# The second layer's search starts between the maxima: passes, copies, additions and mask lists moved in a fused graph kernel

## The chip, the core and the metric

The kernel runs on one core of a Trainium2 chip. The core has five engines with instruction queues of their own: TensorE (matmuls and transposes through it), VectorE, ScalarE, GpSimd and SyncE, which here issues the transfers. They share an on-chip memory (SBUF) and the banks that matmuls write (PSUM), and order each other by semaphores. The metric is the device time of one execution in microseconds (us); lower is better.

## The reference, cut to what matters

Four graph layers follow each other on 1354 nodes with 512 features, each of the form `x = x + layer(relu(layernorm(x)), adj)`. The change touches the third and the fourth; in the counting of the kernel's semaphores and of this text, the third layer has two steps, which are called layer 0 and layer 1 of the search below.

```
def _adj_from_feats(Xa, W1, W2, W3):          # third layer, called twice (s = 0, 1)
    logits = (Xa @ W1) @ W2 @ (Xa @ W3).T
    order = argsort(-logits, axis=1)
    probs = softmax(logits sorted by order, axis=1)
    k_i = sum(cumsum(probs) < 0.9, axis=1) + 1     # smallest set with 90% of the mass
    keep the first k_i of each row, the rest -inf; return softmax(masked, axis=1)
for s in range(2):
    A = _adj_from_feats(Xa, W1, W2, W3)
    Xf = R @ Xf                                    # R: adjacency with rows normalised
    Xa = A @ Xa
    Z = Z + (Xf @ U1s[s] + Xa @ U2s[s])
return layernorm(X + Z) * gamma + beta
...
# fourth layer: graph attention, 8 heads of 64
e = leaky_relu(e_src[:, :, None] + e_dst[:, None, :], 0.2)
e = where(adj[None] > 0, e, -9e15)
h = elu(softmax(e, axis=-1) @ Wh)                  # then four dense layers
```

## The kernel before

Nodes are cut into 11 tiles of 128 rows ("rows" 0 to 10 below are such tiles). Everything stays in SBUF; each engine has its program written out by hand, so the order on an engine is the order of the code, and nothing reorders it.

**The search.** The top 90% of a row is found without sorting. E holds exp(logit - maximum); a threshold in each row is found by halving: 24 rounds of "sum of the entries above mid, is it at least 0.9 of the total". VectorE does this for rows 2 to 8 (`OWN_ROWS`): `halve` issues for each round seven passes (line 1143, one instruction over 1354 columns with a sum) and two small steps (lines 1151, 1154). ScalarE does it for rows 0, 1 and then 9, 10 (`LEAD_ROWS`), two rows side by side in 48 trials each: line 592 and line 600 are the two passes of a trial, GpSimd does two small steps (469, 470), line 608 (`judge`) gives the verdict, line 613 moves the threshold. A trial with its steps is called a slot; 96 slots make the search of one layer. `visit_first` and `visit_second` put other work of ScalarE behind given slots, by the lists `TURNED`, `SCALED`, `XA_TURNED`, `SCORES`, `P_SCALED`, `P_TURNED`, `XU_KEPT`, `G2_KEPT` and the number `WA_KEPT`.

**How a search starts.** `logits` on TensorE (line 1600) writes the logits of a tile into one of two groups of three banks; `row_max` on VectorE (line 1133) takes the maximum; `softmax` on ScalarE (line 580) writes the exponentials to E, and `stage_q` (line 571) stages the operand of the tile after the next. The order of tiles is `LOGIT_ROWS`: 2 to 8, then 0, 1, 9, 10. VectorE takes eight maxima, then begins round 0, with the last three maxima between its passes. Its passes write a scratch region: in round 0 in SBUF, later alternately in SBUF and in the PSUM banks that the logits used.

**Additions.** While the search runs, TensorE forms R @ Xf tile by tile (line 1464). VectorE adds each product (`add_p3`, line 1179, in layer 0; `add_p4`, line 1185, in layer 1) behind the round that `P_ADDED` names; the product of tile t+2 waits for the addition of tile t. In layer 1 an addition also waits for ScalarE's copy `keep_xu` (line 686).

**Selection.** After round 15 VectorE waits for the verdicts of ScalarE's first pair (`end_lead`, line 961 the first instruction behind the wait) and selects rows 0 and 1 (`select`, lines 1250 to 1264, some 10 us for a row); after round 23 it selects rows 2 to 8, then 9 and 10. A value 15.5 in `P_ADDED` is an addition between the selections of rows 0 and 1. The selected tile is turned by TensorE (`turn_pt`, line 1614), copied by ScalarE (`turned`, line 659; for rows 5 to 10 of layer 0 `turned_late`, line 646, behind `scale_p`, line 638), and used in the attention product (line 1709). The selected tiles lie in two buffers, so `select` of row t waits until row t-2 is turned. In layer 1 VectorE adds the attention product of row t-2 behind the selection of row t (`add_attention`, line 1191). `masks` on ScalarE (lines 760, 764) prepares the fourth layer's masks behind the second search.

**Heads.** For each head and each of 11 tiles, VectorE forms a tile T (line 1427) from a high row in SBUF and a low row in PSUM, GpSimd adds the mask (line 483), except for the tiles in `BY_VECTOR`, where VectorE does (line 1432); ScalarE takes the exponential (line 870), TensorE multiplies (line 1807). Even heads give VectorE tiles 3 and 9, odd heads 2, 5 and 9. From head 2 on, VectorE also inverts the sums in even heads (line 1395), and in odd heads divides (line 1400) and finishes the ELU (line 1419). `keep_low` on ScalarE (line 903) copies the next head's low row behind tile 8.

## Time and profile before

| | us |
|---|---|
| runs of the kernel | 1699.08, 1699.82, 1700.38 |
| median | 1699.82 |
| the profiled execution | 1699.65 |
| its span, from first to last instruction | 1697.6 |
| VectorE busy | 1430.1 |
| TensorE busy (matmuls) | 1385.6 |
| ScalarE busy | 1111.5 |
| GpSimd busy | 640.1 |

The profiled execution took 2.05 us more than its span. The engines overlap, so the busy times don't add up; what matters in a stage is which engine the others wait for. In the rows further down the first column of a timeline is the start in us from the span's start, the second the duration, then engine, line and operation, output and input with their sizes, and in brackets how long the engine was idle ahead of it and who ended that.

### The profile page before, as it was taken

Reading aid. Unit: us, or ns where it says so; the run is one execution under the profiler, and the core shown is the slowest. Engines: PE = TensorE matmul, PEld = TensorE weight load, DVE = VectorE, ACT = ScalarE, POOL = GpSimd, SP = SyncE. Lnnn points to the kernel's source line nnn. Section 1 sums busy time; section 2 is a strip of 40 time slices with the busy share of each in tenths; the row PEclk is TensorE's granted clock in tenths of the full one; section 3 lists DMA queues with packets and bytes.
Section 4 is the critical chain, followed back from the end, with each engine's and each line's share of the span. In section 5 each row is a group of like instructions: output and inputs, shape, how many; then the busy total and the mean of one; then the engine's idle time right before and its main releaser. Section 6 shows DMA issues by size and latency. Waiting matters only on the chain.

```text
span 1697.6 us, 13526 instructions
## 1 busy us (share of the span) xinstructions
PE 1385.6 (82%) x4001; PEld 673.2 (40%) x4001; DVE 1430.1 (84%) x2116; ACT 1111.5 (65%) x1751; POOL 640.1 (38%) x489
## 2 busy tenths in 40 slices
PE   6999999987999860577799999769899106998998
PEld 3444444543444330354344444334464003444443
DVE  6654657459989999995998999999988999888874
ACT  3301214359999999954799999998637104777762
POOL 0000002204446546500355666652000007999950
PEclk9999999998999975798999999879988557999999
DMA  7702232010012100000201111301205011112201
GB/s 286 262 0 69 102 118 86 18 68 1 0 52 68 34 1 0 1 0 1 84 1 35 51 35 35 136 22 69 85 35 203 33 67 46 55 63 69 57 31 65
DMA packets 30032, 103.69 MB, mean 61 GB/s; under 512 B 4961, under 2 KB 5857, under 8 KB 29833
## 3 DMA queue, kind: packets, MB, share of 16 engines
q1 hardware_dynamic: 29960, 102.86, 17.4%
q8 instruction: 30, 0.49, 0.1%
q14 instruction: 42, 0.34, 0.1%
HBM read 96.99 MB, written 5.86 MB: 61 GB/s over the span
## 4 chain that ended last, share of the span: by engine, by line
DVE 44%; PE 29%; issue 10%; POOL 9%; ACT 7%; DMA 0%; SPq 0%; DVEq 0%; ACTq 0%; POOLq 0%
DVE arena L1143 10%; DVE ps L1143 10%; POOL arena L483 9%; DVE arena L1344 7%; PE ps L1464 7%; PE ps L1491 5%; PE ps L1538 4%; DVE ps L1257 3%; PE ps L1709 2%; PE ps L1508 2%; DVE arena L1250 2%; DVE arena L1259 2%; DVE arena L1261 2%; DVE arena L1254 2%; PE ps L1600 2%
## 5 line engine op out<-in xcount | busy, mean ns | idle before, releaser
L1464 PE MATMUL ps<-arena 128*128 128x512 f32 x858 | 377.4, 596 | 15.6 <-ACT arena L670 11.0
L1143 DVE SCALAR_TENSOR_TENSOR arena<-arena 128x1354 bf16<-128x1354 f32 x176 | 285.2, 1623 | 0.6
L592 ACT ACTIVATE arena<-arena 128x1354 bf16<-128x1354 f32 x192 | 273.5, 1424 | 9.8 <-POOL arena L463 3.9
L469 POOL TENSOR_SCALAR arena<-arena 128x1 f32<-128x1 f32 x192 | 168.4, 877 | 278.7 <-ACT arena L592 277.1
L600 ACT ACTIVATE arena<-arena 128x1354 bf16<-128x1354 f32 x192 | 270.8, 1410 | 0.0
L1143 DVE SCALAR_TENSOR_TENSOR ps<-arena 128x1354 f32<-128x1354 f32 x160 | 260.9, 1631 | 0.4
L483 POOL TENSOR_TENSOR arena<-arena 128x1354 f32<-128x1354 f32 x68 | 219.8, 3266 | 96.1 <-DVE arena L1427 96.1
L1464 PEld LDWEIGHTS ps<-arena 128*128 128x128 f32 x858 | 163.2, 191 | 218.1 <-issue 200.0
L470 POOL TENSOR_SCALAR arena<-arena 128x1 f32<-128x1 f32 x192 | 224.9, 1171 | 18.6
L1807 PE MATMUL ps<-arena 128*128 128x512 f32 x528 | 209.8, 557 | 21.0 <-ACT arena L888 14.0
L1560 PE MATMUL ps<-arena 128*128 128x512 f32 (+2 forms) x568 | 190.6, 488 | 14.6 <-ACT arena L678 12.5
L1709 PE MATMUL ps<-arena 128*128 128x512 f32 x352 | 167.9, 628 | 19.0 <-ACT arena L659 16.6
L870 ACT ACTIVATE arena<-arena 128x1354 f32<-128x1354 f32 x88 | 123.3, 1420 | 58.3 <-POOL arena L483 57.1
L1427 DVE SCALAR_TENSOR_TENSOR arena<-arena,ps 128x1354 f32<-128x1354 f32 x88 | 138.7, 1617 | 23.3 <-ACT arena L870 14.1
L1807 PEld LDWEIGHTS ps<-arena 128*128 128x128 f32 x528 | 101.6, 195 | 129.1 <-issue 89.6
L1560 PEld LDWEIGHTS ps<-arena 128*128 128x128 f32 x568 | 98.9, 203 | 105.5 <-issue 88.9
L445 POOL TENSOR_TENSOR arena<-arena 128x512 f32<-128x512 f32 x11 | 19.7, 1792 | 319.1 <-ACT arena L527 319.1
L1614 PE MATMUL ps<-arena 128*128 128x128 f32 x242 | 37.9, 316 | 102.2 <-DVE arena L1261 67.6
L1344 DVE CUSTOM_DVE_ANT_0 arena<-arena 128x1354 bf16<-128x1354 f32 x77 | 115.3, 1566 | 0.0
L1709 PEld LDWEIGHTS ps<-arena 128*128 128x128 f32 x352 | 68.7, 203 | 100.6 <-issue 80.7
L1491 PE MATMUL ps<-arena 128*128 128x512 f32 x176 | 77.7, 604 | 9.0 <-DVE arena L960 9.0
L1538 PE MATMUL ps<-arena 128*128 128x512 bf16 x363 | 81.5, 383 | 0.0
(198 smaller groups left out, 1811.9 us busy)
## 6 DMA issues: line engine op xcount, KB each, us to landing
arena<-adjT_blocks SPq DMA_DIRECT2D x44, 704.0 KB, 4.1
arena<-score_rows SPq DMA_DIRECT2D x23, 677.0 KB, 4.2
arena<-adj_rows SPq DMA_DIRECT2D x22, 704.0 KB, 4.3
arena<-adjT_rows SPq DMA_DIRECT2D x22, 704.0 KB, 5.5
arena<-L_gnn_U SPq DMA_DIRECT2D x4, 1024.0 KB, 9.6
x_spill<-arena SPq DMA_DIRECT2D x1, 2816.0 KB, 9.1
arena<-x_spill SPq DMA_DIRECT2D x1, 2816.0 KB, 11.1
arena<-x SPq DMA_DIRECT2D x1, 2048.0 KB, 10.9
```

What stands on the lines that cost most here:

```text
L469: step(e.tensor_scalar(ge[:, c], signs[:, c], float(N), mid[:, c], ALU.add, ALU.mult))
L470: e.tensor_scalar(Fm[:, c], ge[:, c], 0.5, tau[:, c], ALU.mult, ALU.add).then_inc(S["tally"], 1)
L483: e.tensor_tensor(out=TP[k % 4], in0=TP[k % 4], in1=maskT[:, k, 0:N], op=ALU.add).then_inc(S["t_masked"], 1)
L592: e.activation(ACT_SCRATCH[0], E[:, t, :], ACT.Sign, bias=mid[:, t:t + 1], accum_out=signs[:, t:t + 1]).then_inc(S["act_sum"], 1)
L600: e.activation(ACT_SCRATCH[1], E[:, t, :], ACT.Relu, bias=mid[:, t:t + 1], accum_out=bound[:, t:t + 1]).then_inc(S["act_sum"], 1)
L1143: e.scalar_tensor_tensor(out=scratch[passes[0] % 2], in0=E[:, t, :], scalar=mid[:, t:t + 1], in1=E[:, t, :], op0=ALU.is_gt, op1=ALU.mult, ...
L1344: e.tensor_tensor_reduce(out=junk[steps[0] % len(junk)][:, 0:last - first], in0=row[:, first:last], in1=mneg[:, t, first:last], scale=1.0, ...
L1464: last = e.matmul(acc, lhs[:, k, :], rhs[:, k, :], start=(k == 0), stop=(k == NT - 1 and not last_open))
L1491: last = e.matmul(bank(t), Smat[:, k, t * P:(t + 1) * P], F[1][:, k, :], start=(k == 0), stop=(k == NT - 1))
L1560: last = e.matmul(acc, turned[:, c, :], weights[:, c, :], start=(c == 0), stop=(c == DC - 1))
L1709: last = e.matmul(bank(6 + b), STk[b][:, k, :], (F[1], F[3])[s][:, k, :], start=(k == 0), stop=(k == NT - 1))
L1807: last = e.matmul(head_bank(h, c)[:, 0:z - a], WS[b][:, k, :], PP[k % 4][:, a:z], start=(k == 0), stop=(k == NT - 1))
```

## The change

- VectorE takes two maxima (`ROWS_AT_START`), then alternates: pass of round 0 on a row, maximum of the tile two further on. The last two maxima stand in round 1, behind its second and fourth pass (`MAXIMA_BESIDE`). In round 0 each pass waits for its own row's exponential; the threshold's target `tau` is computed behind the passes. Rounds 0 and 1 both write their scratch in SBUF, and the wait for all exponentials stands ahead of round 2.
- ScalarE's copies in the search of layer 0 stand three slots earlier; what followed the search (scaling of row 6, copies of row 4) moves into slots 93 to 95. In layer 1 the copies move by one to three slots.
- VectorE's additions stand a round later, mostly. In layer 0 seven of eleven and in layer 1 all eleven change places; a value such as 21.5 (above 16) now means "behind the fourth pass of round 22".
- ScalarE's mask copies behind the second search are regrouped (one, three, three, four in place of four, three, three, one).
- The heads' lists `BY_VECTOR` are exchanged, and `keep_low` comes behind tile 7.

```diff
-ROWS_AT_START = len(OWN_ROWS) + 1
+ROWS_AT_START = 2
...
-    BY_VECTOR = ((3, 9), (2, 5, 9)) * (HEADS // 2)
+    BY_VECTOR = ((2, 5, 9), (3, 9)) * (HEADS // 2)
...
-    TURNED = ([61, 64, 86, 89, 92], [75, 78, 87, 90, 93, 95])
+    TURNED = ([58, 61, 83, 86, 89], [74, 77, 84, 87, 90, 93])
...
-    WA_KEPT = 84
+    WA_KEPT = 82
...
-    P_ADDED = ([8, 9, 10, 11, 12, 13, 14, 15, 15, 16, 16], [7, 8, 10, 11, 13, 14, 15.5, 16, 17, 19, 20])
+    P_ADDED = ([9, 10, 11, 12, 13, 14, 14, 15, 15.5, 16, 16], [8, 10, 11, 13, 14, 15.5, 16, 17, 19, 20, 21.5])
...
+    MAXIMA_BESIDE = {(0, j): j + ROWS_AT_START for j in range(len(OWN_ROWS))} | {(1, 1): 9, (1, 3): 10}
...
-            masks(0, 4)
+            masks(0, 1)
             turned(1, 6)
             root_of(4, 0)
+            masks(1, 4)
+            turned(1, 7)
             masks(4, 7)
-            turned(1, 7)
-            masks(7, 10)
...
-            masks(10, NT)
+            masks(7, NT)
...
-                    if k == 8 and h < HEADS - 1:
+                    if k == 7 and h < HEADS - 1:
                         keep_low(h + 1)
...
+            def halve(s, r):
+
+                rows, cs, started = OWN_ROWS, OWN_COLUMNS, passes[0]
                 for j, t in enumerate(rows):
+                    if r == 0:
+                        e.wait_ge(S["exp_done"], NT * s + j + 1)
...
+                    scratch = (OWN_SCRATCH if r >= 2 else FIRST_SCRATCH)[passes[0] % 2]
...
+                    if (r, j) in MAXIMA_BESIDE:
+                        row_max(s, MAXIMA_BESIDE[r, j])
+                    if r > FIRST_PICK and j == 3 and r - 0.5 in P_ADDED[s]:
+                        (add_p3, add_p4)[s](P_ADDED[s].index(r - 0.5))
+                if r == 0:
+                    link(ts(tau[:, cs], Zs[:, cs], P_TOP, None, ALU.mult))
...
+                    if r == 2:
                         e.wait_ge(S["exp_done"], NT * (s + 1))
+                    halve(s, r)
```

VectorE at the start of the search of layer 0, before: L1133 is a maximum, L1143 a pass, L960 a small step of the round, and the semaphores that a row waits for stand in brackets.

```order
L1133 TENSOR_REDUCE arena<-ps 128x1 [waits logits] x8
L960 TENSOR_SCALAR arena<-arena 128x7 [waits exp_done]
L1161 MEMSET arena 128x7 [waits link]
L1143 SCALAR_TENSOR_TENSOR arena<-arena 128x1354 [waits link]
L960 TENSOR_SCALAR arena<-arena 128x7
L1133 TENSOR_REDUCE arena<-ps 128x1 [waits logits]
L1143 SCALAR_TENSOR_TENSOR arena<-arena 128x1354
L1143 SCALAR_TENSOR_TENSOR arena<-arena 128x1354 [waits search_e]
L1133 TENSOR_REDUCE arena<-ps 128x1 [waits logits]
```

The same place in the changed kernel, where L1131 is a maximum, L1144 a pass and L958 the small step.

```order
L1289 MEMSET arena 128x7
L1131 TENSOR_REDUCE arena<-ps 128x1 [waits logits,link]
L1131 TENSOR_REDUCE arena<-ps 128x1 [waits logits]
L1144 SCALAR_TENSOR_TENSOR arena<-arena 128x1354 [waits exp_done]
L958 TENSOR_SCALAR arena<-arena 128x7
L1131 TENSOR_REDUCE arena<-ps 128x1 [waits logits]
L1144 SCALAR_TENSOR_TENSOR arena<-arena 128x1354 [waits exp_done]
L1131 TENSOR_REDUCE arena<-ps 128x1 [waits logits]
L1144 SCALAR_TENSOR_TENSOR arena<-arena 128x1354 [waits search_e,exp_done]
```

The passes of round 0 moved from behind the eighth maximum to between the maxima, each with a wait for its exponential.

ScalarE at the end of the search of layer 0, before: L670 copies row 3, L608 is the verdict of a trial, L600 a pass of it, L646 the copy of row 5, L666 the scaling of row 4, L638 that of row 6, L674 a copy of scores.

```order
L670 ACTIVATE arena<-ps 128x512 [waits xa_turned]
L608 ACTIVATE arena<-arena 128x1 [waits act_sum,tally]
L600 ACTIVATE arena<-arena 128x1354 [waits act_sum]
L674 ACTIVATE arena<-ps 128x128 [waits qk2_done]
L646 ACTIVATE arena<-ps 128x1408 [waits att_done,pt_turned]
L608 ACTIVATE arena<-arena 128x1 [waits act_sum,tally]
L666 ACTIVATE arena<-ps,arena 128x512 [waits xa_turned,rk_ready,att_done]
L638 ACTIVATE arena<-arena 128x1354 [waits rk_ready,keep_ready]
```

The same steps in the changed kernel: L648 is the copy of row 5, L668 and L640 the scalings of rows 4 and 6, L676 a copy of scores, L610, L602, L615 and L594 the steps of a trial.

```order
L648 ACTIVATE arena<-ps 128x1408 [waits att_done,pt_turned]
L610 ACTIVATE arena<-arena 128x1 [waits act_sum,tally]
L602 ACTIVATE arena<-arena 128x1354 [waits act_sum]
L615 ACTIVATE arena<-arena 128x1 [waits verdict]
L594 ACTIVATE arena<-arena 128x1354 [waits act_sum,lead_moved]
L668 ACTIVATE arena<-ps,arena 128x512 [waits xa_turned,rk_ready,att_done]
L676 ACTIVATE arena<-ps 128x128 [waits qk2_done]
L640 ACTIVATE arena<-arena 128x1354 [waits rk_ready,keep_ready]
```

The copy of row 5 and both scalings moved ahead of the search's last trials, two of which follow these rows.

## Rows read from the trace of the kernel before

**Rows 1.** The page, part 1: busy time, share of the span, instructions.

```profile
PE 1385.6 (82%) x4001; PEld 673.2 (40%) x4001; DVE 1430.1 (84%) x2116; ACT 1111.5 (65%) x1751; POOL 640.1 (38%) x489
```

**Rows 2.** Timeline of VectorE, start of the search of layer 0.

```profile
352.85 1.57 DVE L1133 TENSOR_REDUCE arena<-ps 128x1 f32<-128x1354 f32 x1 [2.21 <-PE ps L1600]
...
375.56 1.56 DVE L1133 TENSOR_REDUCE arena<-ps 128x1 f32<-128x1354 f32 x1
377.04 1.62 DVE L1143 SCALAR_TENSOR_TENSOR arena<-arena 128x1354 bf16<-128x1354 f32 x1
...
385.24 1.63 DVE L1143 SCALAR_TENSOR_TENSOR arena<-arena 128x1354 bf16<-128x1354 f32 x1
...
396.68 1.64 DVE L1143 SCALAR_TENSOR_TENSOR ps<-arena 128x1354 f32<-128x1354 f32 x1
```

**Rows 3.** Chain that ended last, same stretch: start, duration, engine and line.

```profile
346.81 1.58 DVE arena L1133
...
348.41 1.48 ACT arena L580 x2
...
349.91 0.32 ACT arena L571
```

**Rows 4.** Timeline of ScalarE, the last exponential of layer 0.

```profile
381.74 1.39 ACT L580 ACTIVATE arena<-ps,arena 128x1354 f32<-128x1354 f32 x1 [3.10 <-DVE arena L1133]
```

**Rows 5.** Timelines of VectorE and ScalarE: first addition, verdict, layer 0.

```profile
483.44 0.75 DVE L1179 SCALAR_TENSOR_TENSOR arena<-ps,arena 128x512 f32<-128x512 f32 x1 [6.38 <-PE ps L1475]
...
556.37 0.29 ACT L608 ACTIVATE arena<-arena 128x1 f32<-128x1 f32 x1 [0.24 <-POOL arena L470]
...
569.77 0.16 DVE L961 TENSOR_SCALAR arena<-arena 128x2 f32<-128x2 f32 x1
```

**Rows 6.** Timeline of VectorE, start of the selection of row 7, layer 0.

```profile
733.97 1.63 DVE L1250 SCALAR_TENSOR_TENSOR arena<-arena 128x1354 f32<-128x1354 f32 x1 [0.16 <-PE ps L1614]
```

**Rows 7.** Timelines of VectorE and ScalarE: first additions, verdict, layer 1.

```profile
905.26 0.75 DVE L1185 SCALAR_TENSOR_TENSOR arena<-ps,arena 128x512 f32<-128x512 f32 x1 [1.64 <-ACT arena L686]
...
922.91 0.75 DVE L1185 SCALAR_TENSOR_TENSOR arena<-ps,arena 128x512 f32<-128x512 f32 x1 [5.52 <-ACT arena L686]
...
996.98 0.29 ACT L608 ACTIVATE arena<-arena 128x1 f32<-128x1 f32 x1
...
1006.55 0.17 DVE L961 TENSOR_SCALAR arena<-arena 128x2 f32<-128x2 f32 x1
```

**Rows 8.** Timelines behind layer 1's verdict: additions, turned tiles, attention products.

```profile
1087.24 0.75 DVE L1185 SCALAR_TENSOR_TENSOR arena<-ps,arena 128x512 f32<-128x512 f32 x1
...
1091.98 1.43 ACT L592 ACTIVATE arena<-arena 128x1354 bf16<-128x1354 f32 x1
...
1095.31 1.43 ACT L592 ACTIVATE arena<-arena 128x1354 bf16<-128x1354 f32 x1
...
1096.73 1.32 ACT L659 ACTIVATE arena<-ps 128x1408 f32<-128x1408 f32 x1
...
1132.61 2.58 PE L1614 MATMUL ps<-arena 128*128 128x128 f32 x11 [9.00 <-issue]
1140.70 7.98 PE L1709 MATMUL ps<-arena 128*128 128x512 f32 x12 [5.51 <-ACT arena L659]
...
1149.72 9.61 PE L1709 MATMUL ps<-arena 128*128 128x512 f32 x22
...
1155.36 0.75 DVE L1191 SCALAR_TENSOR_TENSOR arena<-ps,arena 128x512 f32<-128x512 f32 x1
```

**Rows 9.** Heads: GpSimd's group of additions, head 2's additions, starts of heads 3 and 4.

```profile
L483 POOL TENSOR_TENSOR arena<-arena 128x1354 f32<-128x1354 f32 x68 | 219.8, 3266 | 96.1 <-DVE arena L1427 96.1
...
1466.53 27.20 POOL L483 TENSOR_TENSOR arena<-arena 128x1354 f32<-128x1354 f32 x9 [0.40 <-DVE arena L1427]
...
1492.42 3.16 DVE L1427 SCALAR_TENSOR_TENSOR arena<-arena,ps 128x1354 f32<-128x1354 f32 x2 [1.31 <-ACT ps L903]
...
1522.25 7.77 DVE L1427 SCALAR_TENSOR_TENSOR arena<-arena,ps 128x1354 f32<-128x1354 f32 x5 [1.31 <-ACT ps L903]
```

More of the change, by code:

```diff
@@ L259, in col @@
         return c[:, bass.ds(t, 1)]
[L261 to L266 removed]
+    TURNED = ([58, 61, 83, 86, 89], [74, 77, 84, 87, 90, 93])
+    SCALED = [62, 66, 87, 90, 93]
+    XA_TURNED = [63, 85, 88, 91, 94]
+    SCORES = [65, 87, 90, 93, 95]
+    P_SCALED = [90, 93]
+    P_TURNED = [92]
     Y_KEPT = 27
@@ L1135, in _ @@
             passes, mids = [0], [0]
-            def halve(rows, r, scratch=OWN_SCRATCH, beside={}):
-                own, cs, before = len(rows), slice(rows[0], rows[-1] + 1), passes[0]
+            def halve(s, r):
+                rows, cs, started = OWN_ROWS, OWN_COLUMNS, passes[0]
                 for j, t in enumerate(rows):
+                    if r == 0:
+                        e.wait_ge(S["exp_done"], NT * s + j + 1)
                     if passes[0] >= 2:
                         e.wait_ge(S["search_e"], passes[0] - 1)
-                    e.scalar_tensor_tensor(out=scratch[passes[0] % 2], in0=E[:, t, :], scalar=mid[:, t:t + 1], in1=E[:, t, :],
+                    scratch = (OWN_SCRATCH if r >= 2 else FIRST_SCRATCH)[passes[0] % 2]
+                    e.scalar_tensor_tensor(out=scratch, in0=E[:, t, :], scalar=mid[:, t:t + 1], in1=E[:, t, :],
                                            op0=ALU.is_gt, op1=ALU.mult, accum_out=Fm[:, t:t + 1]).then_inc(S["search_e"], 1)
@@ L1147, in halve @@
                         ts(base[:, cs], mid[:, cs], width(r + 1), None, ALU.subtract).then_inc(S["search_s"], 1)
-                    if j in beside:
-                        row_max(*beside[j])
-                e.wait_ge(S["search_e"], before + own)
+                    if (r, j) in MAXIMA_BESIDE:
[4 more added lines that the diff above has]
+                    link(ts(tau[:, cs], Zs[:, cs], P_TOP, None, ALU.mult))
+                e.wait_ge(S["search_e"], started + len(rows))
                 e.tensor_tensor(out=ge[:, cs], in0=Fm[:, cs], in1=tau[:, cs], op=ALU.is_ge).then_inc(S["search_s"], 1)
@@ L1156, in halve @@
                 e.wait_ge(S["own_mid"], mids[0])
-            def begin_own(rows):
-                cs = slice(rows[0], rows[-1] + 1)
-                link(ts(tau[:, cs], Zs[:, cs], P_TOP, None, ALU.mult))
-                link(e.memset(mid[:, cs], 0.5))
             def end_own(rows):
```

17 lines of the change are left out of this document (2 added, 15 removed).

## The prediction

> **What bounds the kernel now.** I read the shares of the page first [rows 1]: VectorE is busy for 84% of the span and TensorE for 82%, so neither alone explains the time; the stage does. In both searches of the second layer VectorE runs one pass after another and the other engines wait for it. Its idle time there lies at known places, and I read those: the start of a search [rows 2, 3], the additions of the adjacency product [rows 5, 7], and the place where VectorE asks for ScalarE's verdicts [rows 5, 7]. Then I read the second search's tail, where TensorE's attention products and VectorE's selection run side by side [rows 8], and last the heads, where GpSimd works without a pause [rows 9].
>
> The start of a search is a ring over two banks: maximum, exponential, staging, three logits matmuls, next maximum of the same bank. The chain shows one turn: maximum at 346.81, exponential at 348.41, staging at 349.91, then the matmuls [rows 3], next maximum at 352.85 [rows 2]: 6.04 us for two rows, of which VectorE uses 3.1. The rest is idle, until the first pass comes behind the eighth maximum.
>
> **The change, part by part.**
>
> *Passes between the maxima.* Where before a maximum and a pass already stand in a row, they take 375.56 to 377.04 for the maximum, 1.48 us, and the pass behind it some 1.55 (seven passes of a round with its small steps take 396.68 - 385.24 = 11.44) [rows 2]. So maximum plus pass is 3.04 us, against 3.02 that the ring gives. A pass needs its row's exponential, which is done 1.60 + 1.50 = 3.10 us after that row's maximum starts [rows 3]; VectorE reaches the pass behind the next row's maximum, 3.04 + 1.48 = 4.5 us after, so it finds it done. By this the maxima start at 352.85, 355.89, 358.92 and so on by 3.03; the ninth at 371.0, and round 0 ends at 373.15. In round 1 the last two maxima cost 1.48 each: round 1 ends at 373.15 + 11.4 + 3.0 = 387.5, against 396.68 before [rows 2]. **VectorE gains 9.2 us in each search.** The last maximum starts at 380.9, its exponential at 382.5, against 381.74 before [rows 4]: **ScalarE's search, and the products paced by it, start 0.8 us later.**
>
> *Layer 0, additions and verdict.* Before, VectorE waited 6.38 us for the first product, at 483.44 [rows 5]. Now the first addition stands a round later; VectorE reaches it at 477.06 + 11.44 - 9.2 = 479.3 and the product comes at 483.44 + 0.8, a wait of 4.9: 1.5 us less. One addition (0.67) leaves the part ahead of the first selection, and one costs a wait of 0.4. So VectorE asks for the verdicts at 569.77 - 9.2 - 1.5 - 0.7 + 0.4 = 558.8; ScalarE gives them at 556.37 + 0.3 + 0.8 = 557.4 [rows 5]. No wait, by 1.4 us. With the moved addition paid back, the rest of layer 0 lies **10.3 us earlier**. ScalarE's copies move by three slots of 1095.31 - 1091.98 = 3.33 us [rows 8], together 10.0, its clock by the same 10.3 once it waits for the first turned tile, so they stay in step with VectorE.
>
> *The copies' tail.* Three slots of search now come behind copies that stood behind the whole search. I walked ScalarE's queue with the durations of the trace, in the times of before: the copy of row 5 ends at 736.3, the scaling of row 6 at 741.8, so row 6 is turned at 743.2; VectorE needs that for row 8, which starts ten us after row 7's 733.97 [rows 6], at 743.9. Row 7 is turned at 753.1, needed at 754.4. Both fit, by 0.7 and 1.3 us; the last rows then wait for VectorE as before. Hidden, therefore; without that cover the loss is the excess of these two, estimated at up to 2 us.
>
> *Layer 1, until the verdict.* Everything starts 10.3 earlier, ScalarE's search 10.3 - 0.8 = 9.5 earlier. VectorE gains 9.2 again; its waits of 1.64 and 5.52 for kept copies [rows 7] shrink to 0.1, since these additions come one or two rounds later; an addition (0.67) moves behind. It would ask at 1006.55 - 10.3 - 9.2 - 7.1 - 0.7 = 979.3. But the last verdict of the first pair is ScalarE's, at 996.98 + 0.29 - 9.5 = 987.8 [rows 7]. **VectorE waits there 8.4 us, where before it waited for nothing**; nothing else on VectorE's queue can pass it. It goes on at -18.8, and with the moved addition the selection of its own rows starts 18.1 us earlier.
>
> *Layer 1, behind the verdict.* The last addition moves into the middle of round 22. It ended at 1088.0 before [rows 8]; now VectorE is there at 1087.24 - 18.8 + 0.7 (one addition) + 11.5 (round 21) + 6.3 (four passes) = 1086.9 and ends at 1087.5, so TensorE's turning of the first tile starts only then, and ScalarE, which is at its slot 74 at 1096.73 - 3.33 - 9.5 = 1083.9, waits some 6 us in it, to 1090.25, against 1096.73 in slot 75 before [rows 8]. Its later slots are only 3.2 us earlier. The copy of row 2 stands in slot 84, which comes at 1126.2; TensorE then starts row 2's product at 1127.5, against 1140.70: -13.2. That product ended at 1154.1 (ten matmuls of the 22 in the row at 1149.72), 1.3 us ahead of VectorE's addition at 1155.36 [rows 8]. Now it ends at 1140.9 and VectorE, at -18.1, is there at 1137.3: **a wait of 3.7 us**, and from there -14.4. The next products are 10.65 us apart (22 matmuls in 9.61 and a turning), and VectorE's selections 11.4, so they stay ahead, by 0.8 at the nearest. The regrouped mask copies on ScalarE fill its waits; the estimate has the copy of row 9 late by 1.6 us, with 2.8 to spare on TensorE. End of the searches: **-14.4**.
>
> *The heads.* GpSimd's mask additions run 27.20 us for the nine of an even head; the odd head 3 takes 1522.25 - 1492.42 = 29.8 [rows 9]. The exchange puts three of VectorE's additions into the even heads, and leaves the odd ones, which also have a division and an ELU on VectorE, with two. GpSimd's additions seem to be held by VectorE's steps on two SBUF operands, two in head 2 and 26 in all (20 additions, 3 divisions, 3 ELU steps). With a for one addition alone and b for one hold, 9a + 2b = 27.20 and 68a + 26b = 219.8 [rows 9] give a = 2.73, b = 1.3. The change leaves all these counts, so only GpSimd's gaps can go, and the two that face a copy of the low row: that copy now comes one exponential earlier. Walking a pair gives 26.8 + 30.2 = 57.0 against 57.4 before, and 1.3 for the first pair: **-2.2** for the four pairs. From below the cost could be +2 (odd heads longer than 30.2), from above a gain of 6, all gaps gone. I take -2.2, nearest to the walk.
>
> The Trainium skill, page "SBUF — State Buffer", section "Who interferes with whom", says that a VectorE instruction with two SBUF inputs and a GpSimd instruction that reads SBUF exclude each other for a whole instruction, whichever starts first. The trace agrees, in GpSimd's additions of mean 3.27 us against the 2.73 worked out for one alone. By that rule exchanging lists between heads takes no blocked time away; by the view that odd heads merely carry too much VectorE work, the exchange would bring 29.8 - 27.2 = 2.6 for each of three odd heads, 7.8 us, and the end would be at 1677.
>
> *Sum.* -14.4 - 2.2 = -16.6 against the profiled execution's 1699.65 us: **1683**. The median of the runs, 1699.82, is 0.2 from it, which I neglect.
>
> **The rivals.**
>
> *Verdict not felt.* If ScalarE's search were done in time, VectorE would run through at 979.3, ScalarE would not wait in slot 74, TensorE would start row 2 at -19.5 and hold VectorE's addition at -20.7: with the heads -22.9, 1677. Against it: the verdict is one chain of 48 trials on ScalarE, paced by nothing that the change shortens. 5%.
>
> *Searches as forecast, heads no better or worse.* The copy of the low row gives GpSimd nothing, or the odd heads with nine additions of GpSimd lengthen: -14.4 or -12.4, 1685 to 1687. For it: the pair's gain is only 0.4 us in my walk. 22%.
>
> *The tail of layer 0 does not fit.* Rows 6 and 7 are turned late by 1 to 3 us, which VectorE's rows 8 and 9 pass on to layer 1: 1684 to 1686. For it: margins of 0.7 and 1.3. 13%.
>
> *Slower.* One mechanism: passes in the ring. If a pass had to wait for the exponential of the row whose maximum has just been taken, a row would cost 1.5 + 1.6 + 1.55 = 4.6 us instead of 3.04, on VectorE and on ScalarE alike. Eight rows in each of two searches give 16 x 1.6 = 25 us: 1683 + 25 = 1708. It decides from 16.6 / 16 = 1.04 us more for each row. Against it: the code's pass reads the row before last, whose exponential is done 1.4 us ahead. 3%.
>
> *The change does not do what it says* (the gain all eaten at the verdicts): ScalarE alone sets layer 0 and 1, -0.2 to +0.2%; 2%. It needs ScalarE to start several us later than computed.
>
> **How the numbers follow.** Forecast 55% at 1683 (1681 to 1684.5), the rivals as given. The range holds the forecast, the heads' and the tail's bounds below and the heads' gain above: 1677.5 to 1687.5. A measurement of this kernel tells about 0.2%, 3.4 us, from no change. Faster by more than that: all but the last two, 0.95; within 0.02; slower 0.03.
>
> **What would show it.** After: maxima some 3.04 us apart with a pass between each two, round 1 ending at 387.5; ScalarE's last exponential at 382.5; no wait at layer 0's verdict; a VectorE wait near 8 us at layer 1's; ScalarE waiting some 6 us for the first turned tile of layer 1; VectorE waiting 3 to 4 us at row 2's attention; head pairs of 57 us. The forecast is wrong if maximum and pass take over 3.3 us together, if VectorE waits between rows 7 and 9 of layer 0, or if a pair of heads takes over 57.5.

## The result, and the profile after

| kernel | median, us | runs | ratio to before | 95% interval |
|---|---|---|---|---|
| before | 1699.45 | 4 (1697.83 to 1700.38) | | |
| changed | 1684.67 | 4 (1682.45 to 1685.38) | 0.991 | 0.9897 to 0.9922 |

The change saves 14.8 us, 0.9%, and its interval stays clear of 1. The forecast was 1683 with a range of 1677.5 to 1687.5, so the time lies inside it, 1.7 above the forecast. The two profiled executions have spans of 1697.6 and 1682.6 us: 15.0 between them, where the sum had 16.6. All positions below are us from the start of a span. An offset, such as -11.7, is a position in the changed kernel less that in the kernel before. Line numbers of the changed kernel differ from those of the kernel before by up to three: VectorE's passes are L1144, its maxima L1131, GpSimd's additions L485, the turning of selected rows L1611.

The page, part 1, of the changed kernel, answers to [rows 1]. GpSimd's 18 us more of busy time lie in its small steps of the searches (per step 0.94 and 1.20 us on average, against 0.88 and 1.17 before), not in the heads, as the row on L485 below shows. Why these steps grew was not followed up:

```profile
PE 1389.8 (83%) x4001; PEld 676.7 (40%) x4001; DVE 1430.0 (85%) x2116; ACT 1111.1 (66%) x1751; POOL 658.1 (39%) x489
```

The timeline of VectorE at the start of layer 0's search, changed kernel, answers to [rows 2]. Columns: start, duration, engine, line, operation, output<-input, shapes, count, and in brackets the idle time ahead with what ended it.

```profile
358.66 1.56 DVE L1131 TENSOR_REDUCE arena<-ps 128x1 f32<-128x1354 f32 x1
...
360.14 1.62 DVE L1144 SCALAR_TENSOR_TENSOR arena<-arena 128x1354 bf16<-128x1354 f32 x1
...
361.68 1.56 DVE L1131 TENSOR_REDUCE arena<-ps 128x1 f32<-128x1354 f32 x1
...
370.76 1.57 DVE L1131 TENSOR_REDUCE arena<-ps 128x1 f32<-128x1354 f32 x1
...
387.23 1.65 DVE L1144 SCALAR_TENSOR_TENSOR ps<-arena 128x1354 f32<-128x1354 f32 x1
```

A maximum and a pass take 3.02 us with no idle time in brackets, where [rows 2] had 2.21 us of it. The ninth maximum starts at 370.76 and round 1 ends at 387.23 (forecast 371.0 and 387.5; before 396.68 for the end of round 1). Of these 9.45 us, 0.25 come from the execution itself, whose first maximum stands at 346.56 instead of 346.81; the change brings 9.2.

VectorE in layer 0, between the layers and in layer 1, changed kernel, answers to [rows 5, 6, 7, 8]:

```profile
482.21 0.75 DVE L1179 SCALAR_TENSOR_TENSOR arena<-ps,arena 128x512 f32<-128x512 f32 x1 [3.13 <-PE ps L1472]
...
557.02 0.17 DVE L959 TENSOR_SCALAR arena<-arena 128x2 f32<-128x2 f32 x1 [0.20 <-ACT arena L610]
...
722.61 1.63 DVE L1250 SCALAR_TENSOR_TENSOR arena<-arena 128x1354 f32<-128x1354 f32 x1 [0.57 <-PE ps L1611]
...
744.23 1.63 DVE L1250 SCALAR_TENSOR_TENSOR arena<-arena 128x1354 f32<-128x1354 f32 x1 [1.18 <-PE ps L1611]
...
777.07 1.57 DVE L1131 TENSOR_REDUCE arena<-ps 128x1 f32<-128x1354 f32 x1 [13.00 <-PE ps L1597]
...
990.41 0.17 DVE L959 TENSOR_SCALAR arena<-arena 128x2 f32<-128x2 f32 x1 [8.49 <-ACT arena L610]
...
1107.26 1.63 DVE L1250 SCALAR_TENSOR_TENSOR arena<-arena 128x1354 f32<-128x1354 f32 x1
...
1143.87 0.75 DVE L1191 SCALAR_TENSOR_TENSOR arena<-ps,arena 128x512 f32<-128x512 f32 x1 [4.01 <-PE ps L1706]
...
1268.24 1.04 DVE L1341 CUSTOM_DVE_ANT_0 arena<-ps,arena 128x842 bf16<-128x842 f32 x1 [3.66 <-PE ps L1660]
```

Read by their brackets, these rows are the ledger of the change. The first product is waited for 3.13 us instead of 6.38. Layer 0's verdict is met with 0.20 us of wait. Two selections of the tail, of rows 7 and 9, wait 0.57 and 1.18. Layer 1's first maximum waits 13.00 us, where before it waited 10.64. The verdict of layer 1 costs 8.49, row 2's addition 4.01. As offsets: the first selection of layer 0 -12.7, its own rows -11.7 at first and -10.2 at the last row selected; the first maximum of layer 1 -7.8; the selection of its own rows -15.6; the end of the searches -11.7; the end of the heads -15.0.

The other engines behind layer 1's verdict, changed kernel, answer to [rows 8]: TensorE turns the first tile and starts row 2's product; ScalarE copies the first tile and row 2's.

```profile
1090.18 2.61 PE L1611 MATMUL ps<-arena 128*128 128x128 f32 x11 [10.57 <-DVE arena L1185]
...
1130.21 8.13 PE L1706 MATMUL ps<-arena 128*128 128x512 f32 x12 [5.43 <-ACT arena L661]
```

```profile
1092.83 1.34 ACT L661 ACTIVATE arena<-ps 128x1408 f32<-128x1408 f32 x1 [6.41 <-PE ps L1611]
...
1128.83 1.32 ACT L661 ACTIVATE arena<-ps 128x1408 f32<-128x1408 f32 x1
```

This is the chain that the prediction described: VectorE's last addition lets TensorE turn the first tile, for which ScalarE waits 6.41 us in slot 74, and slot 84 brings row 2's copy at 1128.83.

GpSimd's additions of the heads, changed kernel, answer to [rows 9]: first their group, then the only three gaps of over 1 us behind the first head's start (of these three rows only the start and the gap matter; their length and count end with the stretch that was asked for).

```profile
L485 POOL TENSOR_TENSOR arena<-arena 128x1354 f32<-128x1354 f32 x68 | 219.7, 3268 | 94.0 <-DVE arena L1424 94.0
```

```profile
1466.46 9.47 POOL L485 TENSOR_TENSOR arena<-arena 128x1354 f32<-128x1354 f32 x3 [1.28 <-DVE arena L1424]
...
1523.30 4.02 POOL L485 TENSOR_TENSOR arena<-arena 128x1354 f32<-128x1354 f32 x1 [1.27 <-DVE arena L1424]
...
1580.13 20.30 POOL L485 TENSOR_TENSOR arena<-arena 128x1354 f32<-128x1354 f32 x6 [1.28 <-DVE arena L1424]
```

A pair of heads takes 1523.30 - 1466.46 = 56.84 us (forecast 57.0, before 57.4), and busy time is unchanged. The durations of the single additions say more than their sum, here of the kernel before (shortest, median and longest in ns, then first and last start):

```profile
L483 POOL TENSOR_TENSOR arena<-arena x68: 2748/2772/4112, 1411.6 to 1634.4; 128x1354 f32<-128x1354 f32 x68
```

There are two kinds and nothing between them: 42 additions take some 2.75 us and 26 take 4.0 to 4.1. These are the prediction's 26 holds and its fitted 2.73 and 2.73 + 1.3 us, now read from single rows. The counts are 42 and 26 in all twelve traces, wherever the additions stand.

### The profile page after: what moved, and what is told of

Read it like the earlier page. It is cut to its first block, busy times and chain, and to the rows that moved or that the text cites. A ratio compares the mean times of both kernels' runs of the same rounds, so it can differ in the third digit from the quotient of the medians.

```text
span 1682.6 us, 13543 instructions
## 1 busy us (share of the span) xinstructions
PE 1389.8 (83%) x4001; PEld 676.7 (40%) x4001; DVE 1430.0 (85%) x2116; ACT 1111.1 (66%) x1751; POOL 658.1 (39%) x489
## 4 chain that ended last, share of the span: by engine, by line
PE 36%; DVE 31%; issue 13%; POOL 11%; ACT 7%; DMA 0%; SPq 0%; ACTq 0%; DVEq 0%; POOLq 0%
POOL arena L485 10%; PE ps L1461 10%; DVE arena L1341 7%; DVE arena L1144 6%; DVE ps L1144 5%; PE ps L1488 5%; PE ps L1535 4%; PE ps L1706 3%; PE ps L1557 2%; DVE ps L1257 2%; PE ps L1505 2%; PE ps L1804 1%; DVE arena L1250 1%; DVE arena L1259 1%; DVE arena L1261 1%
## 5 line engine op out<-in xcount | busy, mean ns | idle before, releaser
L1461 PE MATMUL ps<-arena 128*128 128x512 f32 x858 | 376.8, 595 | 13.1 <-ACT arena L672 11.7
L1144 DVE SCALAR_TENSOR_TENSOR arena<-arena 128x1354 bf16<-128x1354 f32 x182 | 294.9, 1623 | 0.5
L471 POOL TENSOR_SCALAR arena<-arena 128x1 f32<-128x1 f32 x192 | 180.5, 940 | 271.6 <-ACT arena L594 270.2
L594 ACT ACTIVATE arena<-arena 128x1354 bf16<-128x1354 f32 x192 | 273.5, 1424 | 9.7 <-POOL arena L465 3.7
L602 ACT ACTIVATE arena<-arena 128x1354 bf16<-128x1354 f32 x192 | 270.8, 1411 | 0.0
L485 POOL TENSOR_TENSOR arena<-arena 128x1354 f32<-128x1354 f32 x68 | 219.7, 3268 | 94.0 <-DVE arena L1424 94.0
L1144 DVE SCALAR_TENSOR_TENSOR ps<-arena 128x1354 f32<-128x1354 f32 x154 | 251.2, 1631 | 0.7 <-DVE arena L1159 0.3
L472 POOL TENSOR_SCALAR arena<-arena 128x1 f32<-128x1 f32 x192 | 230.9, 1203 | 18.6
L1611 PE MATMUL ps<-arena 128*128 128x128 f32 x242 | 37.8, 316 | 91.8 <-DVE arena L1261 69.6
```

The source lines that it names most:

```text
L471: step(e.tensor_scalar(ge[:, c], signs[:, c], float(N), mid[:, c], ALU.add, ALU.mult))
L472: e.tensor_scalar(Fm[:, c], ge[:, c], 0.5, tau[:, c], ALU.mult, ALU.add).then_inc(S["tally"], 1)
L485: e.tensor_tensor(out=TP[k % 4], in0=TP[k % 4], in1=maskT[:, k, 0:N], op=ALU.add).then_inc(S["t_masked"], 1)
L594: e.activation(ACT_SCRATCH[0], E[:, t, :], ACT.Sign, bias=mid[:, t:t + 1], accum_out=signs[:, t:t + 1]).then_inc(S["act_sum"], 1)
L602: e.activation(ACT_SCRATCH[1], E[:, t, :], ACT.Relu, bias=mid[:, t:t + 1], accum_out=bound[:, t:t + 1]).then_inc(S["act_sum"], 1)
L1144: e.scalar_tensor_tensor(out=scratch, in0=E[:, t, :], scalar=mid[:, t:t + 1], in1=E[:, t, :], op0=ALU.is_gt, op1=ALU.mult, accum_out=Fm[:, ...
```

## The experiments

Ten kernels ran. Each has its own first profile; the whole search region can stand up to 3.0 us later from one profiled execution to the next, because the stage ahead of it does (first maximum between 346.18 and 349.14). Where places of two kernels are compared, the first maximum is subtracted, and this is said.

How far may a difference between two single traces be believed? Four kernels below are the same up to the end of the searches: the changed kernel and the three with edits in the heads alone. From the first maximum to the end of the searches they took 921.7, 921.5, 919.5 and 921.2 us; up to layer 1's first maximum 429.1 to 430.5 of it, and from there 490.4 to 491.2. So under some 2 us over both layers, or 1 us within layer 1, the traces tell nothing.

### Heads: which of their two edits brings the gain

Three runs keep everything ahead of the heads as in the changed kernel. The first has both edits of the heads undone, the second has only the copy of the low row back at its old place, the third only the lists.

```
-    BY_VECTOR = ((2, 5, 9), (3, 9)) * (HEADS // 2)      first and third run
+    BY_VECTOR = ((3, 9), (2, 5, 9)) * (HEADS // 2)
-                    if k == 7 and h < HEADS - 1:        first and second run
+                    if k == 8 and h < HEADS - 1:
```

> The changed kernel with the heads as before: lists of GpSimd and VectorE in their old places, the copy of the low row behind the ninth exponential again. Everything ahead of the heads is the changed kernel. Theory (the two parts add): the searches end at 1268.2 as in the changed kernel, GpSimd's additions of the heads take 226.8 us from first to last as before (223.5 in the changed kernel), so 1684.7 + 3.3 = 1688.0. Rival (the heads' gain needs nothing of its own, it came from the shifted start): 223.5 again and 1684.7. It also takes a second look at TensorE's granted clock between the layers: 2.4 us of the forecast were lost where products of the last rows ran at 1.2 GHz; if that place always falls there, layer 1's first maximum stands at 777.1 again, if not, at 774.7.

> The changed kernel, with the copy of the low row behind the ninth exponential as before; the exchanged lists stay. Theory 1 (the copy brings the gain, the exchange takes no blocked time away): GpSimd's additions of the heads take 226 to 227 us from first to last, some 1688. Theory 2 (the exchange brings it, by balance): 223.5 to 224.5, some 1685.

> The changed kernel with the old lists, and the copy of the low row behind the eighth exponential. Theory 1 (the copy brings the gain): GpSimd's gap of 0.4 us at the start of each head goes, 8 x 0.4 = 3 us, so 223.5 to 224.5 from first to last, some 1685. Theory 2 (the exchange brings it): 226 to 227, some 1688.

| lists | copy of the low row | GpSimd's additions, first to last, us | median of the runs, us |
|---|---|---|---|
| old | behind the ninth | 226.78 | 1686.15 |
| exchanged | behind the ninth | 226.44 | 1685.57 |
| old | behind the eighth | 223.83 | 1683.18 |
| exchanged | behind the eighth (the changed kernel) | 223.51 | 1684.67 |

The first three rows were run side by side, the changed kernel at another time. Of the three, every run of the third kernel (1682.50 to 1684.33) is faster than every run of the other two (1684.91 to 1688.02), by 3.0 and 2.4 us in the medians: the copy brings the gain. The traces give its size: the copy of the low row brings 2.95 us (226.78 to 223.83), the exchange 0.3, which is too little for the runs to show. Theory 1 of both runs holds, although all three medians lie some 2 us below the times expected. GpSimd's group in the three runs, in the order above:

```profile
L485 POOL TENSOR_TENSOR arena<-arena 128x1354 f32<-128x1354 f32 x68 | 219.8, 3269 | 97.0 <-DVE arena L1424 97.0
```

```profile
L485 POOL TENSOR_TENSOR arena<-arena 128x1354 f32<-128x1354 f32 x68 | 219.9, 3271 | 96.1 <-DVE arena L1424 96.1
```

```profile
L485 POOL TENSOR_TENSOR arena<-arena 128x1354 f32<-128x1354 f32 x68 | 219.6, 3265 | 94.4 <-DVE arena L1424 94.4
```

Busy time stays at 219.6 to 219.9 whichever head holds which additions; only the idle time ahead moves. The Trainium skill, page "SBUF — State Buffer", section "Who interferes with whom", says that a VectorE instruction with two SBUF inputs contends with a GpSimd instruction that reads SBUF. The rows agree: the blocked time goes by the number of holds, 26 in each kernel, and not by the head in which they stand. The view by balance, 7.8 us, is refuted by the second run.

The first run's searches ended at 1268.10, the changed kernel's at 1268.24: search and heads add, -11.7 and -3.3.

### The two parts of the searches, each alone

The kernel before with the passes between the maxima and nothing else; then the kernel before with all new places of additions, copies and masks, but with eight maxima ahead of the first pass. Both have the heads as before. The second is built from the changed kernel, so its passes of round 0 also keep the wait for their own exponential and the scratch in SBUF.

```
 the start alone: the changed kernel's halve and MAXIMA_BESIDE, with
     P_ADDED = ([8, 9, 10, 11, ...], [7, 8, 10, 11, ...]) and all of ScalarE's tables as before
 the places alone:
+ROWS_AT_START = 8
+    MAXIMA_BESIDE = {(0, 0): 8, (0, 2): 9, (0, 4): 10}
```

> The kernel before with one part of the change: passes of rounds 0 and 1 between the maxima. Additions, copies, masks and heads as before. Theory (the gain at the start must be let through by the additions' places): VectorE reaches the first addition at 477.06 - 9.2 = 467.9 and waits there for the product until 482 to 484, 14 to 16 us instead of 6.4, and in layer 1 the same 9 us more for the kept copies; nothing is left, 1698 to 1700. Rival (the start gives its 9.2 us in each search whatever the additions do): 1699.5 - 18.4 = 1681; or -9.2, if one of the layers lets it through: 1690.

> The kernel before with the other part of the change: copies, additions and masks at their new places, but eight maxima ahead of the first pass as before; heads as before. Theory (the two parts need each other): the wait of 6.4 us at the first product of layer 0 goes, and the 7.2 us at the kept copies of layer 1, so VectorE stands 13.5 us earlier behind layer 1's verdict, but its last addition comes some 3 us later than in the changed kernel, and with it the turned tiles: row 2's addition waits some 5 us and the searches end 8.5 us earlier than before, 1690 to 1691. Rival (the parts add): the new places bring only what is left when the start's 18.4 us are taken from the measured 11.7, nothing or less, 1699 or more.

The start alone gave 1701.96 (ratio 1.0017, 1.0007 to 1.0027), slightly slower than before and 2 us above the theory's range. The profiled execution, 1704.31, was the slowest of ten. Its first maximum stands 2.3 us later than in the profile before, and from there to the end of the searches it takes 1284.94 - 349.14 = 935.8 us against 1279.94 - 346.81 = 933.1: it is 1.3 us late at the first kept copy of layer 1, and waits 1.5 us more for a square root among the last rows. The gain of 9.2 us is there and is waited away, in both layers. VectorE of that run:

```profile
484.77 0.75 DVE L1183 SCALAR_TENSOR_TENSOR arena<-ps,arena 128x512 f32<-128x512 f32 x1 [14.58 <-PE ps L1476]
...
908.85 0.75 DVE L1189 SCALAR_TENSOR_TENSOR arena<-ps,arena 128x512 f32<-128x512 f32 x1 [12.99 <-ACT arena L688]
```

14.58 answers to 6.38 in [rows 5], 12.99 to 1.64 in [rows 7]. The theory's mechanism holds, with the 14 to 16 us of wait that it named.

The new places alone gave 1693.67 (0.9964, 0.9953 to 0.9975), 6.2 us better than the runs before on its chip, where 8.5 were expected. From the first maximum on, the searches end 5.8 us earlier than before (1275.89 - 348.53 = 927.4 against 933.1); most of what is missing to 8.5 is the clock between the layers, 2.4 us there too (below). Row 2's addition waits 3.60 us in this run, where 5 were expected. So the parts don't add: nothing and some 6 us make 11.5 together, counted from the first maximum. The start gives VectorE time, and the places decide whether it may keep it.

### ScalarE's copies of layer 0

```
-    TURNED = ([58, 61, 83, 86, 89], ...)
+    TURNED = ([61, 64, 86, 89, 92], ...)
     and SCALED, XA_TURNED, SCORES, P_SCALED, P_TURNED and their tail as before
```

> The changed kernel with layer 0's copies at the old slots (three slots, 10 us, later) and those of rows 4 and 6 behind the whole search again. Additions and starts stay. Theory (ScalarE's copies must move with VectorE, since VectorE's selections go two rows ahead at most): the first turned tile is copied at 605 instead of 594.9, VectorE waits for turned tiles in the selections, and layer 1's first maximum stands some 7 to 8 us later than 777.1, about where it stood before (784.9); 1691 to 1693. Rival (the selections have slack and only the tail of the last rows matters): under 3 us later, 1685 to 1688.

It ran in 1689.69 (0.9944), 5.0 us more than the changed kernel. The first copy stands at 605.05 instead of 594.9, VectorE's selections of rows 6 and 7 wait, and layer 1's first maximum stands at 783.70, 6.6 us later. VectorE of that run:

```profile
716.95 1.63 DVE L1254 SCALAR_TENSOR_TENSOR arena<-arena 128x1354 f32<-128x1354 f32 x1 [4.16 <-PE ps L1615]
...
730.21 1.63 DVE L1254 SCALAR_TENSOR_TENSOR arena<-arena 128x1354 f32<-128x1354 f32 x1 [3.32 <-PE ps L1615]
```

The theory's mechanism holds, with 6.6 us instead of 7 to 8: without the move of the copies most of layer 0's gain is lost in the selections. The median lies below the theory's 1691 to 1693; the profiled execution, 1691.59, was the slowest of the four.

### The mask copies behind ScalarE's search

```
-            masks(0, 1)
+            masks(0, 4)
             turned(1, 6)
             root_of(4, 0)
-            masks(1, 4)
-            turned(1, 7)
             masks(4, 7)
+            turned(1, 7)
+            masks(7, 10)
             turned(1, 8)
```

> The changed kernel with the mask copies behind ScalarE's search in the old groups (4, 3, 3 and 1 instead of 1, 3, 3 and 4). Theory: the groups fill ScalarE's waits, and in either order the copies of the turned tiles are in time for VectorE or nearly; the searches' end moves by 0 to +1.5 us, 1684.7 to 1686.2. Rival (the old groups hold row 6's copy behind four masks instead of one, 3 x 1.6 = 5 us, and VectorE waits for it): +3 to +5, 1688 to 1690.

1691.23 us (0.995, 0.9933 to 0.9967): 6.6 more than the changed kernel, outside both expectations. The rival had the cause, not the size: row 6's copy starts at 1181.60 instead of 1171.90. A mask copy is two instructions, 2.7 us together and not 1.6, which makes 8 us for three, and ScalarE waits 1.52 and 0.26 us between them for rows of the adjacency that SyncE's transfers bring. VectorE does not wait for row 6's copy itself but for the square root behind it:

```profile
1184.47 0.18 DVE L1210 RECIPROCAL arena<-arena 128x4 f32<-128x4 f32 x1 [4.59 <-ACT arena L496]
...
1239.61 0.18 DVE L1210 RECIPROCAL arena<-arena 128x3 f32<-128x3 f32 x1 [2.28 <-ACT arena L496]
```

4.59 + 2.28 = 6.9, and the searches end 6.8 later (1275.07 against 1268.24). In the kernel before the same groups cost nothing: there VectorE came to this square root at 1191.33, and row 6's copy, which stands ahead of it on ScalarE, was made at 1185.3. Here VectorE is ready 11.5 us earlier, and the copy, at 1181.6, only 3.7. The prediction gave the regrouping no price. It is worth more than half of the 11.7 us that the searches gained.

### Layer 1's verdict: does the wait of 8.5 us cost anything?

VectorE asks one round later; the second of the two runs also copies rows 2 to 5 a slot earlier; the third moves two things in ScalarE's order behind the search.

```
-FIRST_PICK = 16
+FIRST_PICK = (16, 17)
-    P_ADDED = (..., [8, 10, 11, 13, 14, 15.5, 16, 17, 19, 20, 21.5])
+    P_ADDED = (..., [8, 10, 11, 13, 14, 16, 16.5, 17, 19, 20, 21.5])
 second and third run:
-    TURNED = (..., [74, 77, 84, 87, 90, 93])
+    TURNED = (..., [74, 77, 83, 86, 89, 92])
 third run: masks(0, 1) and masks(1, 4) become masks(0, 4) behind turned(1, 6) and root_of(4, 0);
            root_of(3, 4) and root_of(2, 7) stand ahead of turned(1, 10)
```

> The changed kernel, but VectorE asks for layer 1's first verdicts one round later, behind 17 rounds instead of 16, with two of its additions moved to fit (the sixth and the seventh). Theory (the verdict wait of 8.5 us delays the last addition, and by it ScalarE's copies of the turned tiles): VectorE asks near 994 and waits for nothing, the last addition comes 8 us earlier, at 1081, ScalarE no longer waits in slot 74 (6.4 us), row 2's product starts at 1123.8 instead of 1130.2, the searches end 6.4 us earlier: 1684.7 - 6.4 = 1678.3. Rival 1 (only ScalarE's clock of slots sets row 2's product, its wait in slot 74 is slack): 1684.7. Rival 2 (VectorE alone sets the rest): the full 8.5, 1676.2.

> The same as the run that asks a round later, and the copies of rows 2 to 5 of layer 1 one slot (3.3 us) earlier. Theory: by then the slot of row 2's copy is what VectorE waits for at its addition (6 us), so the whole chain gains the slot's 3.3 us: 1678.3 - 3.3 = 1675.0, and 2.7 us of wait are left at row 2's addition. Rival 1 (TensorE is not there yet: row 1's product, the 32 small projections and their kept copy set row 2's turning, not the slot): 0 to 1 us, 1677.5 to 1678.3. Rival 2 (ScalarE then waits in slot 83 for the turning and is late with later rows): 1679 or more.

> The run that asks a round later and copies rows 2 to 5 a slot earlier, with two more moves behind ScalarE's search: the first mask copy now stands behind the square root that VectorE waits for at 1170.55 (1.07 us), and the two square roots stand ahead of the copy of row 10, for which VectorE waits at 1225.67 (2.25 us). Theory (ScalarE's order gives these back): both waits go or shrink to under 0.3, the searches end some 3 us earlier, 1677.2 - 3 = 1674. Rival (TensorE's products and turned tiles of the last rows set the end, the two waits are cover for others): the end stays within 1 us, 1676 to 1677, with longer waits at 1241 or at the first custom step.

| kernel | median, us | ratio to before | first maximum to end of searches, us | of it from layer 1's first maximum | wait at row 2's addition |
|---|---|---|---|---|---|
| changed | 1684.67 | 0.991 | 921.7 | 491.2 | 4.01 |
| asks a round later | 1679.22 | 0.9876 | 915.2 | 486.1 | 6.01 |
| and copies a slot earlier | 1677.16 | 0.9869 | 914.7 | 486.6 | 3.03 |
| and square roots first | 1675.03 | 0.9862 (0.9846 to 0.9879) | 911.6 | 482.3 | 2.40 |

In the first of these runs VectorE asks at 994.75, without a wait. The stretch from the first maximum to the end of the searches is 6.5 us shorter, which looks like the theory's 6.4. But 1.4 of it lie ahead of layer 1, where this kernel is the same as the changed one; the edit's own gain, counted from layer 1's first maximum, is 5.1 us, and 5.5 in the medians. Rival 1 (0) and rival 2 (8.5) are out; the theory had the mechanism and about 1 us too much. Its rows, layer 1's first maximum, row 2's product and row 2's addition:

```profile
777.55 1.57 DVE L1131 TENSOR_REDUCE arena<-ps 128x1 f32<-128x1354 f32 x1 [13.00 <-PE ps L1597]
...
1126.05 7.17 PE L1706 MATMUL ps<-arena 128*128 128x512 f32 x12 [6.55 <-ACT arena L661]
...
1138.75 0.75 DVE L1191 SCALAR_TENSOR_TENSOR arena<-ps,arena 128x512 f32<-128x512 f32 x1 [6.01 <-PE ps L1706]
```

Row 2's product starts 348.5 us behind layer 1's first maximum, against 1130.21 - 777.07 = 353.1 in the changed kernel: 4.6 earlier, where the theory had 6.4. ScalarE's slot lets no more through, so VectorE waits 6.01 instead of 4.01 there.

The earlier slot brings row 2's addition forward: it stands at 1133.43 - 774.37 = 359.1 from layer 1's first maximum, against 1138.75 - 777.55 = 361.2, so 2.1 us of the slot's 3.3. But the end of the searches gains nothing from there, and the median 2.1 us where the theory had 3.3. The rows of VectorE show who took the rest, a square root behind a mask copy and two behind the copy of row 10:

```profile
1170.55 0.18 DVE L1210 RECIPROCAL arena<-arena 128x4 f32<-128x4 f32 x1 [1.07 <-ACT arena L496]
...
1225.67 0.18 DVE L1210 RECIPROCAL arena<-arena 128x3 f32<-128x3 f32 x1 [2.25 <-ACT arena L496]
```

Here both sides were right in part: the theory at row 2, and at the end the mechanism of rival 2 (ScalarE late with later steps), though not its time of 1679 or more. The third run moves just these two and gains 3.2 us from the first maximum, 4.2 from layer 1's, and 2.1 in the medians; its theory said 3. Both waits are gone; the next square root is waited for 0.97 us at 1230.88. At 0.9862 this version is faster than the kernel before and, by its interval, than the changed kernel (0.9897 at best): some 9.6 us below it.

### TensorE's clock between the layers

Layer 1 started 2.4 us later than the sum had it, and this had no kernel of its own; it is read from all twelve traces. The product of the last row of layer 0, 22 matmuls of 128x128, ends right ahead of layer 1's first logits. TensorE of the kernel before, then of the changed kernel:

```profile
769.92 4.58 PE L1677 MATMUL ps<-arena 128*128 128x128 f32 x22 [1.43 <-ACT arena L646]
...
778.70 2.72 PE L1677 MATMUL ps<-arena 128*128 128x128 f32 x22 [1.43 <-ACT arena L646]
```

```profile
758.65 5.06 PE L1674 MATMUL ps<-arena 128*128 128x128 f32 x22 [1.43 <-ACT arena L648]
...
768.48 5.06 PE L1674 MATMUL ps<-arena 128*128 128x128 f32 x22 [1.43 <-ACT arena L648]
```

The stretches of these products, by the windows view (start:end, length, busy time and count of TensorE, weight loads, VectorE, ScalarE, GpSimd, then the granted clock as a share), before and changed:

```profile
774.00:785.00 11.00, 7.28 (x45) 5.46 (x44) 0.33 (x4) 3.71 (x6) 0.00 (x0) 1.00 0.00 0
```

```profile
768.00:774.00 6.00, 5.06 (x22) 4.77 (x22) 0.00 (x0) 0.82 (x3) 0.00 (x0) 0.51 0.00 0
```

The same 22 matmuls take 2.72 us at a granted clock of 1.00, the upper level of 2.4 GHz, and 5.06 at 0.51, the lower of 1.2 GHz: 2.34 us, which is 13.00 - 10.64 in VectorE's wait. In the traces of before and of the start alone this product took 2.72; in eight others 5.06 or 5.07, and in two 4.1 and 4.5. The first of the runs on the heads asked whether the place repeats: layer 1's first maximum stood at 776.94, as in the changed kernel. TensorE works here in short runs with waits between them: in the changed kernel it is busy for 6.60 us of the 10.20 from 763.6 to 773.8. The Trainium skill, page "TensorE: Matmul & The Clock Gate", section "What's actually happening", says that the default state is the throttled one and that activity releases the throttle; the rows agree with the two levels.

Why this product falls on the high side in two kernels and on the low side in ten is not settled. The two are the only ones in which VectorE's additions of layer 0 stand at their old places; the run with the old copies has ScalarE's old lists of layer 0, but the new places of the additions, and took 4.5. So ScalarE's lists alone don't bring the high level back. Whether the additions' places do, or the time at which these products come, no run separates, and none changed TensorE's work there.

## Why the prediction was right, point by point

- **The ring**: right. 3.02 us a row (3.03 forecast), round 1's end 9.2 us earlier counted from the first maximum (9.2), ScalarE's last exponential at 382.19 (382.5).
- **Layer 0, first product and verdict**: the mechanism was right, a size was off. The first product came at 482.21, not 484.2: the turning of 11 blocks ahead of it took 1.39 us instead of 2.52 and the 22 matmuls behind the turning 9.61 instead of 10.20, the clock again, here in favour (rows below). All eleven other traces have 1.39 at this place, also that of the start alone, so the profile of the kernel before was the odd one, and nothing shows that the change has a part in it. So VectorE waited 3.13 instead of 4.9 and asked at 557.02 instead of 558.8. The slack of 1.4 us at the verdict became a wait of 0.20: any further gain ahead of it would have been waited away. The offset behind it was -11.7 instead of -10.3.
  TensorE ahead of the first product, before and then changed:

```profile
469.98 2.52 PE L1667 MATMUL ps<-arena 128*128 128x128 f32 x11 [2.02 <-ACT arena L682]
```

```profile
470.42 1.39 PE L1664 MATMUL ps<-arena 128*128 128x128 f32 x11 [2.22 <-ACT arena L684]
```

- **The copies' tail**: called hidden, with margins of 0.7 us for row 8 and 1.3 for row 9. Row 8 indeed waits for nothing. Row 9 waits 1.18, and row 7, which the walk didn't price, 0.57. By the prediction's own sign (VectorE waits between rows 7 and 9) this step failed in the profiled execution. The waits took back most of what the first product had given, so that the last selection stood at -10.2; that this is the forecast's -10.3 is luck. They are no fixed price either: of the nine traces with these tables row 9 waits 1.13 to 1.20 us in four, and 0.20 or nothing in five. What differs just ahead is the clock: 8 matmuls between the turnings take 2.07 or 2.08 us in the four and 1.16 to 1.30 in the five. Row 7's wait, 0.16 to 0.60 us in the nine, was not followed up. TensorE and VectorE's row 9 in the changed kernel, then in the run with the exchange alone:

```profile
734.23 2.07 PE L1557 MATMUL ps<-arena 128*128 128x128 f32 x8 [2.38 <-ACT arena L672]
...
744.23 1.63 DVE L1250 SCALAR_TENSOR_TENSOR arena<-arena 128x1354 f32<-128x1354 f32 x1 [1.18 <-PE ps L1611]
```

```profile
733.40 1.16 PE L1557 MATMUL ps<-arena 128*128 128x128 f32 x8 [2.39 <-ACT arena L672]
...
742.41 1.63 DVE L1250 SCALAR_TENSOR_TENSOR arena<-arena 128x1354 f32<-128x1354 f32 x1 [0.20 <-PE ps L1611]
```

  In the run with the low copy alone, where row 9 doesn't wait, layer 1 starts no earlier for it: its first maximum waits 14.19 us instead of 13.00.
- **From layer 0 to layer 1**: the step that failed. I carried -10.3 over unchanged; it was -7.8. The term left out is the last product's clock, 2.34 us of the 2.5; it is more than the whole difference between forecast and measurement, since the heads gave 1.1 us more than forecast.
- **Layer 1's verdict**: right to 0.1 us: a wait of 8.49 (8.4 forecast). The price of this wait at the far end stands in the rival "verdict not felt", -22.9 against -16.6, so 6.3 us; the ask-later run measured 5.1 in layer 1 and 5.5 in the medians.
- **Behind it**: right. ScalarE waited 6.41 in slot 74 (6 forecast), VectorE 4.01 for row 2's product (3.7), and both stand 2.6 to 3.0 us later than forecast, the debt of layer 1's start.
- **Masks**: no price stood in the sum. The regrouping was needed, 6.8 us.
- **Heads**: -3.3 instead of -2.2, in the range. The forecast's own terms, 0.4 for each of three pairs and 1.3 for the first, add to -2.5. The walk had the exchange and the copy together; the runs split them as 0.3 and 2.95. The copy closed more of GpSimd's gaps than I allowed, and three of 1.28 us remain.
- **Sum**: -11.7 - 3.3 = -15.0, against -14.4 - 2.2 = -16.6. The ring, the verdict and row 2's wait carried the forecast. That it came within 1.7 us is in part luck: in layer 0 two errors of 1.5 us cancelled, and of the 2.7 us missing behind it the heads gave 1.1 back.

## What to carry to other kernels

When one engine is made faster at the start of a stage, list every place further on where it meets another engine (product, kept copy, verdict, turned tile, square root) with its slack: here the same 9.2 us in each layer were worth nothing with the old places and some 6 in all with the new ones, and 6.8 us hung on the grouping of mask copies that nobody had waited for before. A wait that appears is not lost in full: 8.5 us at the verdict cost some 5, and asking a round later got them back. Before a difference between two traces is believed, compare traces of kernels that are the same in that stretch, and count from an event right ahead of the edit. Price a TensorE product that follows idle time at both levels of its clock.

## What the runs showed of the hardware that was not expected

- GpSimd's additions of 128x1354 come in two durations only, some 2.75 us and 4.0 to 4.1. The number of long ones, 26 of 68, equals the number of VectorE's instructions with two SBUF operands that the prediction counted in the heads, in all twelve traces and wherever these stand.
- A chain of 22 small matmuls between two waits takes 2.72 us at a granted clock of 1.00 and 5.06 at 0.51, and something between where the level changes within it. Which of the two falls at a fixed place of the program mostly repeats: 5.06 or 5.07 us in eight of the twelve traces, of kernels that differ elsewhere, with VectorE's wait between 12.99 and 13.00 in six of them. At another place, ahead of row 9's selection, it does not.
- The stage ahead of the searches shifts everything behind it by up to 3.0 us between profiled executions (first maximum at 346.18 to 349.14), and the same code behind it takes 919.5 to 921.7 us. That is as much as a whole edit of the heads brings. The 2.95 and 0.3 us of the two edits of the heads could be read because GpSimd's stretch was counted from its own first addition.
